# One state product per sequence, or four on groups of 32 columns

### What does this kernel compute?

```python
qk = jnp.einsum('bhik,bhjk->bhij', qr, kr) * mask[None]     # per head h, causal decay mask
denom = jnp.clip(jnp.abs(qk.sum(-1, keepdims=True)), 1.0, None)
out = jnp.einsum('bhij,bhjd->bihd', qk / denom, vr)
```

### What does the change do?

Instead of one product over all heads, four products run, each on 32 stationary columns (two heads) and the 64 value columns of those two heads. Each writes 32 partitions and 64 columns of the same PSUM region. The blocks off this diagonal are no longer written; they hold what was in the bank before, and the mask multiplies them by zero. Everything else is the same, the read of all 128x256 by VectorE included.

```diff
             def a_state_mm(i):
                 eng.wait_ge(sem("knat"), i + 1)
                 eng.wait_ge(sem("v"), i + 1)
-                mm(f1[:, P:P + VD], knat[:], v[:, i % 2, 0], start=True, stop=True).then_inc(sem("state_ps"), 1)
+                for r in range(4):
+                    rows = slice(32 * r, 32 * r + 32)
+                    last = mm(f1[rows, P + 64 * r:P + 64 * (r + 1)], knat[:, rows], v[:, i % 2, 0, 64 * r:64 * (r + 1)],
+                              start=True, stop=True)
+                last.then_inc(sem("state_ps"), 1)
```

### What does the profiler show before the change?

How to read it: one execution, slowest core, us unless ns; L and a number is a source line. 1 busy time by engine, 2 the same in 40 slices (tenths; PEclk the granted TensorE clock), 3 DMA queues, 4 the chain that set the end, 5 groups by cost and what they waited for, 6 DMA issues and landing times.

```text
span 226.0 us, 5056 instructions
## 1 busy us (share of the span) xinstructions
PE 215.6 (95%) x1794; PEld 186.3 (82%) x1794; DVE 178.6 (79%) x548; ACT 154.2 (68%) x278; POOL 87.5 (39%) x108
## 2 busy tenths in 40 slices
PE   7989889999999999999999999999999999989994
PEld 7658657688878889887988899899988888869994
DVE  2798979779998798899689999895899656875433
ACT  3648658888768669897799786955774856646431
POOL 0001162135164497273717483458027327700000
PEclk9999999999999999999999999999999999999999
DMA  5994000000000010000000000000000000000000
GB/s 166 284 327 127 1 3 1 3 0 0 4 0 3 1 26 0 0 4 1 25 1 0 3 1 23 3 0 3 23 3 0 26 0 3 23 0 1 26 0 23
DMA packets 8072, 6.45 MB, mean 29 GB/s; under 512 B 752, under 2 KB 7152, under 8 KB 8048
## 3 DMA queue, kind: packets, MB, share of 16 engines
q1 hardware_dynamic: 8048, 6.14, 9.5%
HBM read 5.09 MB, written 1.05 MB: 27 GB/s over the span
## 4 chain that ended last, share of the span: by engine, by line
PE 74%; DVE 10%; ACT 5%; issue 5%; POOL 4%; DMA 1%; DVEq 0%; POOLq 0%; ACTq 0%
PE bankm L878 20%; PE bankm L867 20%; PE bank L758 4%; PE bankf L750 4%; POOL prodv L340 4%; PE bankf L691 3%; PE bankf L699 3%; PE bank L789 2%; ACT L499 2%; PE bank L805 2%; PE bank L780 2%; PE bank L767 2%; PE bankf L730 2%; PE bank L824 2%; PE bankf L708 2%
## 5 line engine op out<-in xcount | busy, mean ns | idle before, releaser
L878 PE MATMUL bankm<-w,hT 128*128 128x128 f32 x512 | 66.8, 277 | 0.1
L867 PE MATMUL bankm<-x2T,w 128*128 128x256 f32 x256 | 65.2, 385 | 1.0 <-DVE res L1182 1.0
L878 PEld LDWEIGHTS bankm<-w,hT 128*128 128x128 f32 x512 | 63.5, 192 | 3.2 <-issue 1.1
L647 ACT ACTIVATE hT<-bankm 128x512 f32<-128x512 f32 x64 | 37.3, 596 | 26.3 <-PE bankm L867 25.9
L499 ACT ACT_TABLE_LOAD x42 | 53.9, 1283 | 1.5 <-PEq L1224 0.7
L1182 DVE SCALAR_TENSOR_TENSOR res<-bankm,gate,res 128x128 f32<-128x128 f32 x128 | 38.5, 342 | 19.1 <-PE bankm L878 18.3
L867 PEld LDWEIGHTS bankm<-x2T,w 128*128 128x128 f32 x256 | 45.0, 190 | 7.0 <-DVE res L1182 1.8
L332 POOL TENSOR_TENSOR prod<-qkv 128x384 f32<-128x384 f32 (+5 forms) x12 | 20.3, 1712 | 10.1 <-ACT qkv L509 10.1
L340 POOL TENSOR_TENSOR prodv<-attn_exp,qkv 128x384 f32<-128x384 f32 (+5 forms) x12 | 18.1, 1535 | 8.4 <-ACT attn_exp L615 8.4
L1076 DVE TENSOR_REDUCE ao<-prodv 128x128 f32<-128x256 f32 (+6 forms) x14 | 16.7, 1216 | 0.7 <-POOL prodv L340 0.4
L484 POOL TENSOR_TENSOR cum<-cum,sel 128x8 bf16<-128x8 bf16 x16 | 3.3, 204 | 27.0 <-DVE sel L1150 26.4
(11 more groups left out here) (129 smaller groups left out, 409.5 us busy)
## 6 DMA issues: line engine op xcount, KB each, us to landing
x<-in_x SPq DMA_DIRECT2D x8, 128.0 KB, 4.1
w<-in_w SPq DMA_DIRECT2D x1, 1024.0 KB, 7.2
out<-res SPq DMA_DIRECT2D x8, 128.0 KB, 1.8
con<-in_consts SPq DMA_DIRECT2D x1, 512.0 KB, 4.1
con<-in_consts SPq DMA_DIRECT2D x1, 256.5 KB, 4.1
con<-in_consts SPq DMA_DIRECT2D x1, 256.0 KB, 4.2
rcon<-in_rconsts SPq DMA_DIRECT2D x1, 132.0 KB, 3.3
wqk<-in_wqk SPq DMA_DIRECT2D x1, 128.0 KB, 2.4
```

Of the source, the lines that this page charges most:

```text
L647: eng.activation(hT[:, n % NM], m_banks[n % NM][:].rearrange("p (t n) -> p t n", t=NF), ACT.Gelu_apprx_tanh).then_inc(sem("gelu"), 1)
L867: last = mm(m_banks[n % NM][:, t * SLEN:(t + 1) * SLEN], w1[:, e, t * P:(t + 1) * P], x2T[:, i], start=True, stop=True)
L878: last = mm(m_banks[n % NM][:, c * D:(c + 1) * D], hT[:, n % NM, t, c * P:(c + 1) * P], w2[:, e, t], start=(t == 0), stop=(t == NF - 1))
```

### How long did it take before?

| | |
|---|---|
| time, median of 3 runs | 228.13 us (227.93 to 228.13) |
| span of the profiled execution | 226.0 us |
| TensorE matmul busy (PE) | 215.6 us, 95% |
| VectorE busy (DVE) | 178.6 us, 79% |
| ScalarE busy (ACT) | 154.2 us, 68% |
| the chain of work that ended last | 74% PE, 10% DVE, 5% ACT, 5% issue |
| the state product, L719 | 16 instructions, 5.0 us busy |
| granted TensorE clock | full in all slices of the span |

### What did the forecast say?

TensorE was taken to bound the kernel from the third sequence on. Per product 0.18 to 0.21 us plus 0.27 us replaced 0.43 us; put at 0.06 us a sequence, 0.5 us over eight, this gave 228.6 us, range 227.2 to 229.7 us.

### Did it help?

The edit hardly moved the run time (+0.39%).

The kernel after the change takes 229.37 us (median of 20 runs, 227.48 to 231.74), the kernel before 228.13 us (median of 20 runs, 227.76 to 228.44). The ratio is 1.0039, with a 95% interval of 1.0024 to 1.0055: slower by about 0.4% (the two medians lie 0.5% apart). One execution, of 231.74 us, counts as slow and is left out of this ratio. The spread is as telling as the median: 4.3 us after, 0.7 us before.

A forecast was written before the change was run, and what follows sets the result against it.

The forecast's parts named there:

- TensorE bounds the kernel where the state products run: From the third sequence on, TensorE was taken as always busy: 20.00 us between 60 and 80 us, at full clock.
- The sum: At each state product, eight instructions plus switching to column groups and back: 0.45 to 0.48 us, against 0.43 us before.
- The loads of 32 weight columns pace the eight instructions: In each new state product, weight loads 0.023 to 0.027 us apart set the pace: 0.18 to 0.21 us.
- going to column groups and back: Around each state product, TensorE loses 0.16 us at the end and 0.11 us at the start, about 0.27 us.
- the change of shape: TensorE's switch into four column groups and out again at each state product, claimed to cost about 0.27 us.
- 0.06 us a sequence, 0.5 us over eight: Loss at each state product, 0.02 to 0.05 us raised for a possible delay of the instruction behind, over eight sequences.
- The strongest way to the other side: Next full-width weights load during the groups, holding about 0.21 us: saves 1.6 us, 226.5 us; chance of over 0.2% faster 0.26.

### Why was the prediction right in direction and within its range, and wrong in its cause?

The main cause of the loss is the clock of TensorE. In the profiled execution it was granted 0.50 from about 26.4 to 29.8 us, behind a wait of TensorE of 1.30 us that was 0.94 us before the change. The same instructions took 4.49 us there in place of 3.04 us in another execution of the same kernel whose clock stayed full. Of 31 executions of the changed kernel 15 had a mean clock of 0.993 or less, with spans of 227.4 to 228.7 us; of 57 of the kernel before none had. The other 16 have a median span of 225.8 us, 0.4 us less than the 226.2 us of before: at full clock the change is a small gain.

- **TensorE bounds the kernel where the state products run, from the third sequence on, at the full clock.** Right from the fourth sequence on (from 60 to 80 us it is busy for 20.00 of 20.00 us before and after). Behind the products of the first three it waited 0.56, 0.94 and 0.32 us before the change. The sum charged all eight sequences alike and had no term for the clock, and that was the gap: the loss lies before 31 us.
- **The loads of 32 weight columns pace the eight instructions at 0.18 to 0.21 us, and going to column groups and back costs 0.27 us: 0.45 to 0.48 us in place of 0.43 us.** Right in its sum: 0.09 us on the way in, 0.25 us held, 0.11 us behind, 0.45 us together. The pace is another: the eight start in two fours, 0.08 us apart, and their weight loads have all begun before the second four. The 0.023 us from load to load was a mean over fours. With 0.08 us for each four, 0.16 us go to the eight and 0.29 us to the change of shape (an estimate).
- **0.06 us a sequence, 0.5 us over eight.** This is the step that failed. It raised the sum's own 0.02 to 0.05 us for a delay of the instruction behind, and took it for every sequence. Where TensorE does not wait, the products cost 0.01 to 0.02 us more than before; a whole stretch around one measured 3.03 us beside 3.02 us. With the four products in the last six sequences and one product in the first two the kernel took 228.09 us beside 228.08 us: the change of shape loses nothing that can be measured. That the forecast of 228.6 us lay near the measured 229.37 us was luck, for it got there by another cause.
- **The strongest way to the other side: the next full-width weights load while the groups run, and eight times 0.2 us is saved.** It did not come about: those weights began to load only with their own product, 0.25 us behind the start of the groups, and the time saved was given back at the change of shape. What is gained lies in the first sequence, 0.31 us from the product to the scores (0.95 us in place of 1.26 us), on a chain that waits for the product; the sum had no term for it.

Which place sets off the fall is only in part settled. On one chip 4 of 11 executions of the change had a fallen clock, and 0 of 12 with one product put back in the first two sequences: so it takes the early sequences, as far as so few executions can show it. On another chip it was 1 of 12 with one product put back in the second sequence alone, 2 of 12 with the four products in the second alone, and 1 of 10 with two dummy products behind the second's; the change itself was not run beside these, so their shares do not settle which of the two sequences matters. That more idle time of TensorE is enough, without the four products, is what the kernel before without two dummy products speaks for: 2 of 10 fallen, beside 0 of 35 with them on the same chip. Executions with a mean clock near 0.985 lost about 1 us more than those near 0.992. A mean of 0.985 over 228.5 us makes 6.9 us at half clock, about twice the 3.4 us of the trace (an estimate); no trace shows where.

### What carries over to other kernels?

Ahead of the stretch in which TensorE is full, work that fills a wait can be worth more than its own time: in the second sequence the shorter product only turned 0.94 us of waiting into 1.30 us, which saved nothing there, and with the change half of the executions lost 1.5 us and more to the clock. So for every saving on TensorE ask first whether it shortens the chain or only lengthens a wait, and look at the clock and the spread over many executions, not at one profile. A product split over column groups pays its gain back at the change of shape when it stands alone between full-width products; whether it gains beside others of the same shape was not tried.

### What did the runs show of the hardware?

- The fall of the clock is not the same in each execution of one program: with the same 1.30 us of waiting one trace has it and another has not, and mean clocks came in levels of about 1.000, 0.992 and 0.985.
- A busy PE says nothing of its clock: 2.00 of 2.00 us busy with 9 matmuls at 0.59 and with 20 at 1.00.
- Float32 products on four column groups start in fours. With 64 moving columns the second four came 0.08 us after the first, with 128 (the heads' products) one four came 0.11 to 0.13 us after the other: fewer moving columns do shorten the step. But eight such instructions between full-width products took 0.45 us with the way in and out, no less than the 0.43 us of the two full-width instructions that they replace.
